# Stage 3 of an eight-core hybrid kernel: folded attention weights, heads summed in PSUM, one query half after the other, normalising on GpSimd

**Profiler page.** How to read it: one execution, slowest core, us unless ns; L and a number is a source line. 1 busy time by engine, 2 the same in 40 slices (tenths; PEclk the granted TensorE clock), 3 DMA queues, 4 the chain that set the end, 5 groups by cost and what they waited for, 6 DMA issues and landing times.

```text
span 708.1 us, 11436 instructions; the slowest of 8 cores (702.7 to 708.1 us)
## 1 busy us (share of the span) xinstructions
PE 588.6 (83%) x4143; PEld 441.3 (62%) x4143; DVE 450.4 (64%) x885; ACT 415.2 (59%) x901; POOL 188.0 (27%) x214
## 2 busy tenths in 40 slices
PE   3799998997879588999999999876979336956997
PEld 2588887886345266888888888653545112534775
DVE  4679897996335458867678676536653784724365
ACT  2378885877246447765666655437756423225795
POOL 1336554664024200000000000014675724300033
PEclk9899999999889879999999999965887756855899
DMA  8300000000000000000000002035000000000000
GB/s 206 106 3 2 2 2 1 3 2 1 8 7 1 0 1 0 1 1 1 2 1 1 2 0 69 1 80 200 0 1 0 0 0 1 0 1 0 0 1 15
DMA packets 7182, 12.87 MB, mean 18 GB/s; under 512 B 3944, under 2 KB 5544, under 8 KB 6744
## 3 DMA queue, kind: packets, MB, share of 16 engines
q1 hardware_dynamic: 7128, 12.16, 5.9%
HBM read 11.63 MB, written 0.26 MB: 17 GB/s over the span
## 4 chain that ended last, share of the span: by engine, by line
PE 64%; DVE 16%; ACT 6%; issue 6%; POOL 4%; DMA 2%; SPq 1%; POOLq 1%; ACTq 0%; DVEq 0%
PE ps L311 9%; PE ps L313 8%; PE ps L312 8%; PE ps L558 4%; PE ps L787 4%; PE ps L592 4%; POOL XO L1956 3%; PE ps L579 2%; PE ps L810 2%; PE ps L711 2%; PE ps L701 2%; DMA X<-in_x 2%; PE ps L569 2%; PE ps L976 2%; PE ps L705 1%
## 5 line engine op out<-in xcount | busy, mean ns | idle before, releaser
L1230 DVE TENSOR_REDUCE nmax<-ps 128x1 f32<-128x128 f32 (+3 forms) x64 | 48.0, 751 | 33.5 <-PE ps L768 32.7
L307 POOL TENSOR_TENSOR moe_wgl<-moe_wg,moe_wgh 128x8 fp32r<-128x8 f32 x2 | 0.4, 204 | 247.2 <-ACT moe_wgh L1669 247.2
L1956 POOL TENSOR_TENSOR XO<-XO,moe_yw 128x512 f32<-128x512 f32 x24 | 38.1, 1588 | 98.9 <-DVE moe_yw L1359 97.2
L1560 ACT ACTIVATE od<-ps 32x256 f32<-32x256 f32 x128 | 47.9, 375 | 25.7 <-PE ps L592 24.5
L1701 ACT ACTIVATE prob<-ps,nmax 128x128 f32<-128x128 f32 (+3 forms) x64 | 48.0, 750 | 15.4 <-DVE nmax L1230 15.2
L307 DVE TENSOR_TENSOR moe_hl<-moe_h,moe_hh 128x512 fp32r<-128x512 f32 x48 | 35.6, 746 | 31.0 <-ACT moe_hh L1772 30.3
L1899 POOL TENSOR_TENSOR prob<-prob,sum 128x512 f32<-128x512 f32 x32 | 37.0, 1156 | 66.4 <-DVE sum L1084 66.3
L787 PE MATMUL ps<-ident,prob 128*128 128x128 f32 x288 | 42.0, 273 | 0.0
L558 PEld LDWEIGHTS ps<-k,qm 64*64 64x64 f32 x1024 | 34.1, 141 | 11.4 <-issue 11.4
L592 PE MATMUL ps<-probT,vw 64*128 64x128 f32 x512 | 37.2, 284 | 4.0 <-ACT vw L1551 3.9
L307 DVE TENSOR_TENSOR pTl<-ps,pTh 128x512 fp32r<-128x512 f32 x64 | 34.6, 583 | 8.5 <-ACT pTh L1712 8.5
(11 more groups left out here) (309 smaller groups left out, 1651.8 us busy)
## 6 DMA issues: line engine op xcount, KB each, us to landing
moe_w<-in_moe_w SPq DMA_DIRECT2D x2, 2048.0 KB
X<-in_x SPq DMA_DIRECT2D x4, 512.0 KB, 9.0
wqkv<-in_wqkv SPq DMA_DIRECT2D x1, 1536.0 KB, 11.0
moe_w<-in_moe_w SPq DMA_DIRECT2D x2, 512.0 KB
wmaskf<-in_wmask SPq DMA_DIRECT2D x1, 768.0 KB, 6.9
wproj<-in_wproj SPq DMA_DIRECT2D x1, 512.0 KB, 10.9
phi_low<-pg SPq DMA_DIRECT2D x4, 64.0 KB, 1.9
out<-XO SPq DMA_DIRECT2D x1, 256.0 KB, 2.0
```

The costliest lines, as they stand in the source:

```text
L307: return eng.tensor_tensor(dst, whole, high.bitcast(F32), ALU.subtract)
L1230: dve.tensor_reduce(nmax2[:, t:t + 1], s[:, 0:(t + 1) * P], AX.X, ALU.max, negate=True)\
L1560: ins = act.activation(od[r, n % 2, :, :, :].rearrange("p h s q -> p s h q"), own, ACT.Copy)
L1956: pool.tensor_tensor(XO[:, x], XO[:, x], m.yw[:, e % 2, :], ALU.add).then_inc(xa_done, 1)
```

**Starting point.**

- time, median of 3 runs: 708.18 us
- profiled execution, its own time: 709.83 us
- span of its slowest core: 708.1 us
- busy in the span: PE 588.6, DVE 450.4, ACT 415.2, POOL 188.0 us
- chain that ended last: PE 64%, DVE 16%, ACT 6%, issue 6%, POOL 4%
- mean granted TensorE clock, slowest core: 0.884

**Reference program.**

```python
def _L2_attn_ref(x, w_qkv, w_proj, b_proj):
    B, N, C, H = (4, 1024, 128, 8)
    SCALE = C ** (-0.5)
    b, n, c = x.shape
    qkv = (x @ w_qkv).reshape(b, n, 3, H, c)
    qkv = jnp.transpose(qkv, (2, 0, 3, 1, 4))
    q, k, v = (qkv[0], qkv[1], qkv[2])
    attn = jnp.einsum('bhqc,bhkc->bhqk', q, k) * SCALE
    causal_mask = jnp.triu(jnp.ones((n, n), dtype=bool), k=1)
    attn = jnp.where(causal_mask, -jnp.inf, attn)
    attn = jax.nn.softmax(attn, axis=-1)
    out = jnp.einsum('bhqk,bhkc->bhqc', attn, v)
    out = jnp.transpose(out, (0, 2, 1, 3)).reshape(b, n, H * c)
    return out @ w_proj + b_proj
```

**Patch.** In stage 1 (at groups 10 and 18) TensorE multiplies, head by head, Wq with Wk and Wv with Wproj; the four results of 128x512 are split into high and low parts (`w3h`, `w3l`) in place of the split of the loaded weights. In stage 3 the keys are the input `xh`/`xl` itself, so that only queries and values are made, in pieces spread over the loop. The 64 tiles now go by query half first, then by head. GpSimd multiplies the exponentials by the inverse row sum before they are transposed. The weighted sums of all heads accumulate in one PSUM bank for each half, so that the output projection, its copy and the addition by head are gone. The order of the work on VectorE and ScalarE within a tile is written anew. The layout of the loaded `wqkv` is transposed on the host. The diff, cut to its core (of removed code only the parts that set the order on VectorE and ScalarE):

```diff
         sC = ExitStack()
-        qh = sb("qh", [P, 2, N], F32R, where=sC)
-        ql = sb("ql", [P, 2, N], F32R, where=sC)
-        kh = sb("kh", [P, 2, N], F32R, where=sC)
-        kl = sb("kl", [P, 2, N], F32R, where=sC)
+        qh = sb("qh", [P, 2, TT], F32R, where=sC)
+        ql = sb("ql", [P, 2, TT], F32R, where=sC)
         vh = sb("vh", [P, CL, H2 * P], F32R, where=sC)
         vl = sb("vl", [P, CL, H2 * P], F32R, where=sC)
         nmax2 = sb("nmax2", [P, 8], where=sC)
-        sum2 = sb("sum2", [P, 2, CL], where=sC)
-        rsum2 = sb("rsum2", [P, 2, CL], where=sC)
-        acc2 = sb("acc2", [P, CL, P], where=sC)
-        pTh = sb("pTh", [P, 8, TT], F32R, where=sC)
-        pTl = sb("pTl", [P, 8, TT], F32R, where=sC)
-        o2 = sb("o2", [P, TT], where=sC)
-
-        early_l1 = sb("early_l1", [P, 2, TT], F32R, where=sC)
-        early_l = [early_l0, early_l1]
-
-        def turned_places(t, c, n):
-
-            q = slice(t % 4 * P, (t % 4 + 1) * P)
-            if t >= 4:
-                return [(0, n, pTh[:, c:c + n, q], pTl[:, c:c + n, q])]
-            return [(m, min(2, n - m), early_h[:, m:min(m + 2, n), q], early_l[m // 2][:, 0:min(2, n - m), q])
-                    for m in range(0, n, 2)]
+        sum2 = sb("sum2", [P, 4], where=sC)
+        rsum2 = sb("rsum2", [P, 4], where=sC)
+        pTh = sb("pTh", [P, 2, CL, TT], F32R, where=sC)
+        pTl = sb("pTl", [P, 2, CL, TT], F32R, where=sC)
...
+        FOLD_AT = (10, 18)
+
+        TILES, UNITS = 2 * H2 * 4, 2 * H2
         TURN_LAG = 3
-
-
-        TURN_BANK = [(4,), (5,), (4,), (5,), (4, 5), (1, 5), (4, 3), (1, 5)]
-
-
-        SPLIT3 = 10
-        W3_PIECES = 6
-
-        def w3_piece(w, piece):
-            part, heads = divmod(piece * H2 // 2, H2)
-            return w[:, part, heads:heads + H2 // 2, :]
+        PV_LAG = 7
+
+        def tile_of(s):
+
+            u, i = divmod(s, 4)
+            return u // H2, u % H2, 4 * (u // H2) + i
+
+        def turns(s):
+
+            t = tile_of(s)[2]
+            return [(s % 2, 0, t + 1)] if t < 4 else [(0, 0, 4), (1, 4, t - 3)]
+
+        def turned(bank, s):
+
+            return (s - bank) // 2 + 1 if s < TILES // 2 else TILES // 4 + s - TILES // 2 + 1
+
+        def made_at(s):
+
+            pieces = []
+            if s % 4 == 1 and s // 4 + 1 < UNITS:
+                pieces.append(("q", s // 4 + 1, 7 if s // 4 < 10 else 6))
+            values = {0: (3, 0), 3: (0, 1), 7: (1, 1), 11: (2, 1), 15: (3, 1), 19: (4, 0), 23: (5, 0), 27: (6, 0),
+                      31: (7, 0), 35: (4, 1), 43: (5, 1), 47: (6, 1), 51: (7, 1)}
+            if s in values:
+                pieces.append(("v", values[s], 6 if s == 0 or s > 35 else 7))
+            return pieces
+
+        FIRST_MADE = [("q", 0, 7), ("v", (0, 0), 6), ("v", (1, 0), 5), ("v", (2, 0), 4)]
+        MADE = FIRST_MADE + [piece for s in range(TILES) for piece in made_at(s)]
+        MADE_INDEX = {piece[:2]: n for n, piece in enumerate(MADE)}
+
+        def made_before(n):
+
+            return max([0] + [m + 1 for m in range(n) if MADE[m][2] == MADE[n][2]])
+
+        def values_made(u):
+
+            hf, hg = u // H2, u % H2 // 4
+            return 1 + max(MADE_INDEX["v", (m, hg)] for m in range(4 * hf + 4))
...
+                    wait(pe, w3l_ready, 2 * (b - 1))
...
+                def fold(k):
+
+                    wait_loaded(pe, 2)
+                    wait(pe, pj0_out, PIECES * (FOLD_AT[k] // NB + 1))
+                    for j in range(2):
+                        for h in range(4):
+                            head = 4 * j + h
+                            right = wqkvT[:, 1, head, :] if k == 0 else wproj[:, head, :]
+                            mm = pe.matmul(ps[:, 6 + j, h * P:(h + 1) * P], wqkvT[:, 2 * k, head, :], right, start=True, stop=True)
+                        mm.then_inc(w3_mm, 1)
+
...
+                    if n in FOLD_AT:
+                        fold(FOLD_AT.index(n))
...
+                def make(n):
+
+                    kind, what, bank = MADE[n]
+                    wait(pe, pc_low, made_before(n))
+                    if bank == 6:
+                        wait(pe, xo_done, n >= MADE_INDEX["q", 11])
+                    if kind == "q":
+                        hf, g = divmod(what, H2)
+                        part, x, at = g // 4, BOTH[hf], slice(g % 4 * P, (g % 4 + 1) * P)
+                        mm = in_parts(pe, ps[:, bank, :], w3h[:, part, at], w3l[:, part, at], xh[:, x], xl[:, x])
                     else:
+                        m, part = what
+                        x = slice(m * P, (m + 1) * P)
+                        mm = in_parts(pe, ps[:, bank, :], xh[:, x], xl[:, x], w3h[:, 2 + part, :], w3l[:, 2 + part, :])
+                    mm.then_inc(pc_mm, 1)
+
+                def scores(s):
+                    hf, g, t = tile_of(s)
+                    p = s // 4 % 2
+                    wait(pe, pc_low, MADE_INDEX["q", s // 4] + 1)
+                    wait(pe, ex_done, s - 3 if hf == 0 else s - 1)
                     keys = (t + 1) * P
+                    qs = slice(s % 4 * P, (s % 4 + 1) * P)
                     for c in range(0, keys, TT):
                         w = min(TT, keys - c)
+                        dst = ps[:, s % 4 if hf == 0 else 2 * (s % 2) + c // TT, 0:w]
                         last = c + w == keys
+                        in_parts(pe, dst, qh[:, p, qs], ql[:, p, qs], xh[:, c:c + w], xl[:, c:c + w], stop=not last)
                         if last:
                             mm = pe.matmul(dst[:, w - P:w], identb[:], cmask[:], start=False, stop=True)
                     mm.then_inc(sc_mm, 1)
 
+                def transposes(s):
+                    wait(pe, nm_done, s + 1)
+                    if s < 2:
+                        wait(pe, pc_low, len(FIRST_MADE))
+                    for bank, first, n in turns(s):
+                        wait(pe, t_low[bank], turned(bank, s) - 1)
+                        for m in range(n):
+                            mm = pe.transpose(ps[:, 4 + bank, m * P:(m + 1) * P], prob_keys(s, first + m, 1), ident[:])
+                        mm.then_inc(t_mm[bank], 1)
+
+                def weighted(s):
+
+                    u, part = divmod(s, 4)
+                    hf, g = divmod(u, H2)
+                    if part == 0:
+                        wait(pe, pc_low, values_made(u))
+                        if u == 0:
+                            wait(pe, pc_low, MADE_INDEX["v", (3, 0)] + 1)
+                        if u == H2:
+                            wait(pe, pc_low, MADE_INDEX["q", 10] + 1)
+                        for bank in range(2):
+                            wait(pe, t_low[bank], turned(bank, 4 * u + 3))
+                    per = hf + 1
+                    for m in range(per * part, per * (part + 1)):
+                        c = max(0, (m - 4 * hf) * P)
                         hs = slice(g * P, (g + 1) * P)
+                        mm = in_parts(pe, ps[:, 6 + hf, c:TT], vh[:, m, hs], vl[:, m, hs], pTh[:, u % 2, m, c:TT], pTl[:, u % 2, m, c:TT],
+                                      start=(g == 0 and m == 0), stop=(g == H2 - 1 and m == 4 * hf + 3))
+                    if part == 3:
+                        mm.then_inc(pv_mm, 1)
+
+                made = len(FIRST_MADE)
+                for n in range(made):
+                    make(n)
+                for s in range(TILES + PV_LAG):
+                    if 0 <= s - TURN_LAG < TILES:
+                        transposes(s - TURN_LAG)
+                    if s < TILES:
+                        scores(s)
+                    if s >= PV_LAG:
+                        weighted(s - PV_LAG)
+                    if s < TILES:
+                        for piece in made_at(s):
+                            make(made)
+                            made += 1
                 end_stage(pe, k)
...
+                    if n in FOLD_AT:
+                        for j in range(2):
+                            k = 2 * FOLD_AT.index(n) + j
+                            dve.wait_ge(w3h_ready, k + 1)
+                            low(dve, w3l[:, k, :], ps[:, 6 + j, :], w3h[:, k, :]).then_inc(w3l_ready, 1)
...
             def stage3(k):
                 wait_loaded(dve, 2)
...
+
+                def low_piece(n):
+
+                    kind, what, bank = MADE[n]
+                    wait(dve, pc_out, n + 1)
+                    if kind == "q":
+                        ins = dve.scalar_tensor_tensor(ql[:, what % 2, :], ps[:, bank, :], SCALE, qh[:, what % 2, :].bitcast(F32),
                                                        ALU.mult, ALU.subtract)
                     else:
...
-                def add_head(g, blk):
-
-                    wait(dve, op_mm, 2 * g + blk + 1)
-                    wait(dve, rc_done, 8 * g + 4 * blk + 4)
-                    wait(dve, xo_done, 2 * (g - 1) + blk + 1)
-                    for m in range(4):
-                        t = 4 * blk + m
```

(226 more changed lines are left out.)

147 lines of the change are left out of this document (14 added, 133 removed).

**Effect.** The kernel now needs 1.1% more time.

| | before | after |
|---|---|---|
| time, median | 707.42 us (6 runs) | 716.74 us (6 runs) |
| ratio of the times, 95% interval | | 1.011, 1.0093 to 1.0127 |
| span of the profiled slowest core | 708.1 us | 715.1 us |
| busy PE, DVE, ACT, POOL | 588.6, 450.4, 415.2, 188.0 us | 574.8, 421.2, 392.6, 233.8 us |
| chain that ended last | PE 64%, DVE 16%, ACT 6% | PE 50%, DVE 22%, ACT 11% |

The medians take in all six runs; the ratio leaves out one run before (765.52 us) and two after (737.50 and 737.57 us) that fell in a slower state of the chip.

What follows compares the result with a forecast made beforehand. A closed VectorE-ScalarE loop bounds stage 3: 193 us for tiles, 19 for pieces, 14 for start and end, about 226, 17 more than before; stage 1 adds 1 to 2. Forecast 726 us, 8 in 10 between 711 and 742.

Steps and rivals of the forecast that it cites:

- The loop: Stage 3: maximum, exponential, copy and subtraction of VectorE and ScalarE form a closed loop, so each of 64 tiles costs their sum.
- The loop's price: Stage 3: about 3.0 us a tile, 193 us for 64 tiles, plus 19 us for 28 query and value pieces.
- Start and end: Stage 3: four first pieces, then last transposes, weighted sums and adding, estimated at 14 us.
- TensorE's saving: Stage 3: less work on TensorE alone would cut the stage from 209 us to about 180.
- GpSimd free of charge: Stage 3: GpSimd's normalising, below 2 us a tile, has two turns of the loop to finish and costs nothing.
- Stage 1: Folding matmuls add about 4 us, less splitting gives back 2 to 3; net 1 to 2 us.
- The way to the other side: Stage 3: looser loop, TensorE stays the limit with lighter load, about 682 us; chance of over 2% faster 0.11.

**Why the prediction was right in its direction and its cause, and wrong in its size.**

**The main cause.** The new order of VectorE's work put VectorE and ScalarE into a closed loop that costs 34 us in stage 3, and this ate up the 31 us that the change had taken off the stage. Both numbers are measured: with VectorE's maximum put ahead of the subtractions and TensorE's scores ahead of the transposes, and nothing else altered, stage 3 takes 180.0 us, against 214.3 us in the changed kernel and 210.9 us in the kernel before. On the median core 3.4 us are thus lost in stage 3, and 6.2 us more in stage 1, where the folding stands; some 4 us are won back behind stage 3 and at the start, and its span grows by 5.2 us (704.8 to 710.0 us). The rest of the 9 us (707.42 to 716.74 us) lies in the slowest core, which sets the time: it took 715.1 us in the profiled execution, 5.1 above the median core, where before it took 708.1 us, 3.3 above it, and that in an execution 2.4 us slower than the kernel's median. It had the lowest granted clock of its eight in either kernel (0.883 and 0.884); no run shows why it falls further behind now.

**The loop, right.** The forecast read from the diff that VectorE's subtraction for tile s-3 needs ScalarE's copy, which stands behind the exponential of tile s-1, which needs the maximum of tile s-1, and that VectorE does the next maximum only behind that subtraction. The trace shows the chain link by link, with gaps of 0.04 us or less from maximum to exponential and from the first copy to the first subtraction, and ScalarE idle for 92.0 us ahead of its exponentials. Opened, the loop gave 35 us back (681.28 us). Closed by the same order on VectorE in the kernel before, it cost 48 us (758.25 us against 709.95), although that kernel's TensorE was busy without a gap. The Trainium skill, "Perfetto Trace Analysis", section "Tensor Engine Instruction (MATMUL, LD_WEIGHTS)", says that VectorE's, ScalarE's and GpSimd's queues are strictly first in, first out; the effect of the order in these runs agrees.

**The loop's price, mis-sized: this step failed.** The forecast added the durations of one turn's instructions, taken from the profile before, less 0.1 us, to 3.0 us a tile, or 193 us for the 64, and 19 us for the pieces made in between: 212 us. On the profiled core it took 193.4 us, from the first maximum at 269.1 us to the last row sum, read by 462.5 us.

About half of the 19 us is overlap. From the maximum of 896 columns to the next maximum the durations, added in the forecast's way, are 1.08 + 1.01 - 0.10 + 0.19 + 0.59 + 0.68 + 0.29 = 3.74 us (maximum, exponential, its overlap with the read, accumulator read, first copy, two subtractions), and the turn took 3.54 us. On one engine an instruction starts before the one ahead of it has ended in the profile: the accumulator read 0.11 us earlier, the copy behind it 0.09, the second subtraction 0.07, the maximum behind it 0.08. The forecast took off the first of these alone. Net of hand-offs of 0.02 to 0.04 us from engine to engine, that leaves 0.11 us in a turn with one subtraction and 0.20 us in a turn with two. Over the 63 turns from the first maximum to the last the durations add up to 200.8 us, and the turns took 191.0 us. The other half is in the forecast's terms themselves, above all the subtraction, 0.83 us a tile where it was 0.78, and the hand-offs: without the pieces the durations measured in those turns average 2.88 us, not 3.0, which makes 8.5 us. The Trainium skill, "Perfetto Trace Analysis", section "DVE / Act Engine Instruction (TENSOR_ADD, Activation, etc)", says that a slice lasts until the memory has acknowledged the last write, while the next instruction may begin to prefetch once the former has finished executing; the overlaps of 0.07 to 0.11 us agree with it.

**Start and end, mis-sized the other way.** They were put at 14 us and took 21.7 on the profiled core: 8.3 us from the start of the subtraction that makes `xl` to the first maximum, and 13.4 us from the last row sum on. The first of these was 7.4 us on the median core; on the profiled one the four first pieces ran at a mean granted clock of 0.56 (262.5 to 269 us). Together with the loop that is 215.1 us on this core and 214.3 us on the median core, against a forecast of 226. Stage 3 thus grew by 3.4 us and not by 17; 1.9 us of that difference come from the forecast's 209 us for the stage before, which by the measure used here took 210.9.

**TensorE's saving, right in kind.** The forecast put the stage near 180 us if TensorE alone set the pace, from 17 us of output projections and 8 to 11 us for 48 matmuls of 512 columns. The kernel with both orders turned round has it at 180.0 us. That the two agree so closely is partly luck: the 48 matmuls are a third of the projections (144 before, 96 after) and not half of them as the forecast said, and in the first query half of that kernel TensorE still had gaps (51.20 us busy of 56). The saving was real, and nothing in the changed kernel could use it.

**GpSimd free of charge, right.** Without the 47.8 us of normalising, stage 3 took 214.3 us as with it; the transposes that need a tile's product are due only two turns later.

**Stage 1, mis-sized.** The forecast was a net 1 to 2 us, and 6.2 us were measured. The folding matmuls took 3.9 us (1.95 us twice), as expected. What was missed is where they stand: shortly ahead of the next image's padding and projection, in the PSUM banks that the projection uses. TensorE stood 2.95 us ahead of that projection on every core, both times, where it had stood 1.76 and 2.73 us before; and behind the waits the 16 matmuls of the projection took up to 3.78 us in place of 2.08, in 13 of 16 cases, for 3 of 16 in the kernel before. With the foldings moved to five groups later, stage 1 was 4.0 us shorter and the kernel took 710.21 us. That leaves 2.2 us; that these are the matmuls less what the old splitting of the weights had cost was not measured by itself.

**Behind stage 3, left out of the forecast.** What follows got 3.5 us shorter (240.8 to 237.3 us), a term that the forecast did not have. Of these, 2.0 us lie right behind the stage, and there the granted clock differs: over the first 12 us its mean was 0.50 on seven of the eight cores in the kernel before, and 0.86 on seven of the eight in the changed one.

**The range** of 711 to 742 us held the time at its lower end, and that is in part luck, as stage 3 grew by 13.6 us less than forecast and stage 1 by some 5 us more. The way to the other side that was named, a looser loop that leaves TensorE the limit, did not come about in the changed kernel; the kernel with both orders turned round is what it described, 681 us against the 682 then given.

**What to carry to other kernels.**

When two engines hand a tile to and fro, write down for each the order of its instructions in one turn, follow the waits round until you are back at the same instruction, and count by how many tiles the round has advanced. That many tiles share its time. In the changed kernel VectorE did the subtraction of tile s-3 ahead of the maximum of tile s, and ScalarE the copy of tile s-3 ahead of the exponential of tile s. The round is maximum s-1, exponential s-1, copy s-3, subtraction s-3, maximum s: one tile, and the four times add up for each, however idle either engine looks. With the maximum ahead of the subtraction, and ScalarE's order as it was, the same round ends at maximum s+1, and two tiles share it.

So on VectorE and TensorE put the newest tile's short, urgent work (maximum, scores) ahead of the old tile's: VectorE's order alone gave 11 us in the stage, both gave 34. A busy share of matmuls does not show this: TensorE was 92% busy (14.55 of 15.80 us) in the closed loop, and the same 86 matmuls fitted into 13.93 us; the weight loads' share, 75% against 86%, was the better sign. The Trainium skill, "Perfetto Trace Analysis", section "Identifying the Most-Contended Engine", recommends it over the matmuls' share; these windows agree.

**What the hardware showed that was not expected.**

A pause of TensorE can cost more than itself. On one core the granted clock behind a wait of 2.95 us was 0.50, that is 1.2 GHz, from 71 to 77 us, and 16 matmuls took 3.78 us; behind a wait of 1.76 us at the same place, in the kernel with the foldings moved, it was 1.00, or 2.4 GHz, and the 16 took 2.08 us. The same wait does not always have this effect: of the eight cores of one execution three kept the full clock behind the 2.95 us and five did not, so that cores with the same work differ in time. The Trainium skill, "TensorE: Matmul & The Clock Gate", section "Part 1: The HAM clock gate (the 'warmup' mystery)", gives 1.2 GHz for the idle state and 2.4 GHz for the busy one; the two levels here are these.

Without the normalising, three cores were granted less clock behind stage 3 (a mean of 0.82 for 0.91 in the last 75 us, read on one of them) and took about 12 us more than the rest; no run settles why.
